# Attention's shift rows copied in one run, and routed rows gathered per block in token order: two changes to a fused attention and expert kernel

## Chip, cores and metric
The kernel runs on one core of a Trainium2 chip. The metric is the device time in microseconds (us) of one execution, the median of several runs. Engines: PE is TensorE, PEld its weight loads, DVE VectorE, ACT ScalarE, POOL GpSimd, SP SyncE.

## The reference, cut to what matters
```python
x = x + attention(layernorm(x), ctx)       # x: 4 x 512 x 512; ctx: 4 x 512 x 256; 16 heads of 32
x = x + experts(layernorm(x))
# attention: two softmaxes over one key axis of 512 columns (496 "main" and 16 "dca"), added
s = q @ k.T * HD ** -0.5;  p = softmax(s);  ctx = p @ v
# experts: 2048 tokens, 7 routed experts of which each token takes its best two, and one shared expert
_, ids = top_k(gate + gate_bias, 2);  probs = softmax(gate at ids)
u = xt @ Wup + bup;  g = silu(u @ Wgate + bgate) * u;  eo = g @ Wdown + bdown      # per expert
out = sum over the two experts of probs * eo + shared(xt)
```

## The kernel before
Everything runs in one launch, as five stages that hand over with a barrier of all engines: `project` (queries, keys, values), `attend`, `output` (output projection, second layernorm, routing, first half of the shared expert), `routed`, `late` (second half of the shared expert, the sum of the parts). Products are made of float16 high and low halves. Each engine's instructions stand in an order written by hand, and semaphores tie the engines together.

**attend.** The 64 pairs of batch and head are worked in 16 groups of four, in 19 periods that overlap three groups: in period p group p is `new`, p-1 is `now`, p-2 is `old`. All eight PSUM banks are taken: four for plain scores (a_psS), two for transposed scores (a_psT), one for values (a_psO), and one (a_psX) that holds in turn the maxima turned into rows, the denominators, and the dca values.
- `scores(p, i)` (L992) makes the scores of four heads for one tile of 128 queries; `maxima(p, i)` on DVE (L933, L934) takes their negated maxima. There is one set of banks, so scores i+1 wait for maxima i.
- `max_rows(p)` (L999) turns the maxima of a group into rows in a_psX, and ACT's `max_row(n)` (L879) copies the two shift rows of one head beside its queries. It waits until `scaled_dca` has read a_psX.
- `scores_t(w, k)` (L1009) makes a transposed tile with the shift added in the product; two of them (a pair) fill a_psT and ACT's `exps` (L890) turns them into p_t. A head has two pairs, a group eight; the next pair waits for the exps of the one before.
- `four` (L1016) is called by `values(gr, k)`, `sums`, `third_sums`, `last_sums` (the denominators in a_psX) and `dca`. `sums` overwrites a_psX and so waits for all four copies of L879; it also waits for POOL's `p_sums` (L843).
- DVE's `turned_sums` (L939), `inverses` (L945, L948), `scaled_dca` (L957), `main_inverse` (L952), `scaled_main` (L962) finish the old group.
- In periods 2 to 13 ACT also scales one piece of an expert's weights (`scale_half`, L208), after the exps of head 2 of `now` and ahead of those of head 3.

Before the change the order within a period puts two of the four copies after head 3's pairs of one period and two between head 0's pairs of the next. DVE takes maxima 1 and 2, then the denominators, then maxima 3. SP also writes 38 blocks of zeros into xs_dram here (L816).

**output.** PE makes the projection per token tile, DVE the residual and the normalised rows xn2 (16 tiles kept in SBUF), PE the router's logits. DVE then works out, in a chain of small instructions, the place of each token in a list sorted by expert (`slot`, L1429): 36 blocks of 128 rows in use with this input, padded to NBLK = 38. POOL waits for it and scatters the 16 tiles twice into xs_dram, 32 indirect DMAs (L1241), and waits until all have landed. Meanwhile PE makes the shared expert's `up`, `gate`, `down` for the first 1024 tokens in two groups (L1515, 12 matmuls each), with `gated` and `gated_low` on DVE (L1353, L1357) between gate and down; DVE's `down` (L1364) writes two y buffers that SP stores.

**routed.** One step per block. `step(n)` on PE: up product of block n (12 matmuls into e_psU), half the down product of n-2, transposes of g of n-1 (e_psGT) and of u of n (e_psUT), the other half, transposes of the rows of block n+1 (e_psX, L1753), gate product of n. SP loads the rows of block n+2 from xs_dram as soon as a row buffer of two is free (L1628), the biases and the stores of y. POOL independently converts the weights of experts 2 to 7 and of the shared one: 42 halves, each one DMA of 512 KB (L183) and three passes (L193, L198, L201), two raw buffers. Its loop is rolled for experts 2 to 5; there the DMA addresses are computed and a small extra instruction (L1674) stands ahead of each load. For experts 6 and 7 and the shared one the code is unrolled.

**late.** POOL gathers the results of both experts per token (L1887), 32 indirect DMAs; DVE adds them (L1960).

Of the kernel before, what the change touches and what calls it, by code (L numbers as in the profile page):

```python
# [31 lines left out]
P = 128  # L32
B = 4
# [25 lines left out]
UNROLL = 4  # L59
E_EARLY = 2  # L60
# [26 lines left out]
def build(nc, t, out, upto=99, dbg=None):  # L87
# [17 lines left out]
    with ctx:  # L105
# [5 lines left out]
        xs_dram = dram("xs_dram", (NSLOT, D), F32)  # L111
# [13 lines left out]
        CONST = 2848 + 256 + 2 * HD * 4 + 2 * 32  # L125
# [11 lines left out]
        blk_w = const("blk_w", [P, NBLK], I32)  # L137
        ws_tile = const("ws_tile", [P, 1], F32)
# [7 lines left out]
        wo = nc.alloc_sbuf_tensor_at("wo", [P, 2, KD, D], F16, offset=WO_AT)  # L146
        V_AT = (WO_AT - V_BYTES) // 32 * 32
# [3 lines left out]
        zero = nc.alloc_sbuf_tensor_at("zero", [P, D], F32, offset=O_AT + (B - 1) * KD * 2 * S * 2)  # L151
# [22 lines left out]
        xs_zeroed = sem("xs_zeroed")  # L174
# [28 lines left out]
        def scale_half(act, raw, loaded, arrived, k, half, m, n, piece):  # L203
# [541 lines left out]
def attend(nc, t, sem, g_):  # L745

    ident_b, ones, v_all, oT_all, q_stk, k_stk, q_hi, k_hi, zero, loaded, hi_loaded = (
        g_[k] for k in "ident_b ones v_all oT_all q_stk k_stk q_hi k_hi zero stk_loaded hi_loaded".split())
# [21 lines left out]
    zeroed = sem("a_zeroed")  # L770
    CLEAR_AT = 2 * G

    with ExitStack() as ps:  # L773
# [19 lines left out]
        def _(sp):  # L793
# [5 lines left out]
            for u in range(N):  # L799
# [3 lines left out]
                n = u - CLEAR_AT  # L803
                if n == 0:
                    sp.wait_ge(zeroed, 1)
# [9 lines left out]
                if 0 <= n < NBLK:  # L815
                    sp.dma_start(g_["xs_dram"][n * P:(n + 1) * P, :], zero[:, :]).then_inc(g_["xs_zeroed"], 16)  # L816
# [6 lines left out]
        def _(pool):  # L823

            pool.memset(nm[:, :, :, :], 0.0).then_inc(s["nm0"], 1)
            pool.memset(zero[:, :], 0.0).then_inc(zeroed, 1)
            pool.wait_ge(zeroed, 1)
# [46 lines left out]
        def _(act):  # L874
# [17 lines left out]
            def hi_part(gr):  # L892
                b, c = divmod(gr, KD)
                act.wait_ge(s["o_sum"], gr + 1)
                if b == B - 1 and c == 0:
                    act.wait_ge(g_["xs_zeroed"], 16 * NBLK)
# [3 lines left out]

            for p in range(PERIODS):
# [1194 lines left out]
```

## Time and profile before
| | us |
|---|---|
| median of 3 runs (lowest, highest) | 1060.17 (1059.81, 1060.41) |
| the profiled execution | 1063.63 |
| its span, first to last instruction | 1062.0 |
| PE busy | 925.9 (87%) |
| DVE busy | 653.6 (62%) |
| POOL busy | 614.1 (58%) |
| ACT busy | 464.8 (44%) |

Times in the trace count from the start of the span. `attend` runs from 178.9 to about 463, `output` from 465, `routed` from 604 to about 985, `late` to the end. In a row, the bracket at the end tells how long the engine sat idle before the instruction and what released it. Busy time is no measure of what bounds a stage: PE's 87% is an average over stages with different limits.

### The profile page before, as it was taken

Reading aid. Unit: us, or ns where it says so; the run is one execution under the profiler, and the core shown is the slowest. Engines: PE = TensorE matmul, PEld = TensorE weight load, DVE = VectorE, ACT = ScalarE, POOL = GpSimd, SP = SyncE. Lnnn points to the kernel's source line nnn. Section 1 sums busy time; section 2 is a strip of 40 time slices with the busy share of each in tenths; the row PEclk is TensorE's granted clock in tenths of the full one; section 3 lists DMA queues with packets and bytes.
Section 4 is the critical chain, followed back from the end, with each engine's and each line's share of the span. In section 5 each row is a group of like instructions: output and inputs, shape, how many; then the busy total and the mean of one; then the engine's idle time right before and its main releaser. Section 6 shows DMA issues by size and latency. Waiting matters only on the chain. (4 is left out here: it accounts for less than half of the span.)

```text
span 1062.0 us, 17127 instructions
## 1 busy us (share of the span) xinstructions
PE 925.9 (87%) x5077; PEld 404.0 (38%) x5078; DVE 653.6 (62%) x1022; ACT 464.8 (44%) x844; POOL 614.1 (58%) x554
## 2 busy tenths in 40 slices
PE   1789894698988988879999389999999999999898
PEld 1345452111111211136644134454455444554343
DVE  5877774777877878447766145455545545443288
ACT  2365663667767777622353012322232223232440
POOL 0465556257667676443107488899899999000660
PEclk9899997599999999989999689999999999999899
DMA  7134445234444431123325754565556655444763
GB/s 262 35 103 132 137 135 168 70 134 175 146 170 166 142 110 62 51 72 134 132 83 219 278 159 159 186 198 176 177 180 198 187 175 171 119 119 179 279 198 139
DMA packets 104521, 162.31 MB, mean 153 GB/s; under 512 B 10904, under 2 KB 53912, under 8 KB 104080
## 3 DMA queue, kind: packets, MB, share of 16 engines
q1 hardware_dynamic: 90240, 115.13, 34.1%
q0 software_dynamic: 12896, 45.10, 12.2%
q10 hardware_dynamic: 1328, 1.36, 0.4%
q8 instruction: 30, 0.49, 0.2%
q14 instruction: 27, 0.22, 0.1%
HBM read 108.08 MB, written 53.48 MB: 152 GB/s over the span
## 5 line engine op out<-in xcount | busy, mean ns | idle before, releaser
L933 DVE TENSOR_REDUCE nm<-a_psS 128x4 bf16<-128x1984 f32 x64 | 142.7, 2229 | 63.8 <-PE a_psS L992 61.9
L890 ACT ACTIVATE p_t<-a_psT 128x512 f32<-128x512 f32 x256 | 138.9, 595 | 64.8 <-PE a_psT L1009 63.1
L843 POOL TENSOR_TENSOR p_sum<-p_t,p_t 128x512 f32<-128x512 f32 x64 | 81.4, 1273 | 93.6 <-ACT p_t L890 92.7
L1763 PE MATMUL e_psU<-w_exp,e_xT 128*128 x456 | 107.4, 386 | 7.6 <-issue 3.4
L1763 PE MATMUL e_psY<-w_exp,e_gT 128*128 x456 | 110.7, 379 | 0.9 <-ACT e_y L1704 0.9
L1763 PE MATMUL e_psG<-w_exp,e_uT 128*128 x456 | 106.5, 384 | 2.5 <-DVE e_uT L1718 2.5
L201 POOL TENSOR_TENSOR w_exp<-e_raw,w_exp 128x1024 f32 (+1 forms) x42 | 90.1, 2144 | 6.0 <-POOL e_raw L198 4.5
L1009 PE MATMUL a_psT<-q_stk,k_stk 98*128 98x512 f16 x256 | 85.8, 400 | 4.0 <-ACT p_t L890 1.5
L193 POOL TENSOR_TENSOR w_exp<-e_raw,ws_tile 128x1024 f32 (+1 forms) x42 | 80.2, 1909 | 6.1 <-DMA e_raw<-in_L_ffn_Wup_dram 5.2
L1690 ACT ACTIVATE e_gT<-e_psGT 128x512 f16<-128x512 f32 x38 | 22.7, 597 | 125.1 <-PE e_psGT L1753 125.1
L1745 DVE TENSOR_TENSOR e_g<-e_g,e_u 128x512 f32<-128x512 f32 x38 | 58.8, 1547 | 26.4 <-ACT e_g L1711 26.4
L1711 ACT ACTIVATE e_g<-e_g 128x512 f32<-128x512 f32 x38 | 23.9, 630 | 107.8 <-DVE e_g L1721 107.8
L1763 PEld LDWEIGHTS e_psU<-w_exp,e_xT 128*128 128x128 f16 x456 | 42.1, 99 | 71.8 <-issue 27.9
L1016 PE MATMUL a_psO<-p_t,v_all 128*32 128x512 f32 x512 | 68.8, 611 | 0.1
L1763 PEld LDWEIGHTS e_psG<-w_exp,e_uT 128*128 128x128 f16 x456 | 42.3, 99 | 54.5 <-issue 10.4
L1763 PEld LDWEIGHTS e_psY<-w_exp,e_gT 128*128 128x128 f16 x456 | 44.5, 98 | 46.6 <-issue 1.4
L1009 PEld LDWEIGHTS a_psT<-q_stk,k_stk 98*128 98x128 f16 x256 | 17.9, 97 | 111.4 <-issue 67.3
L1241 POOL DMA_INDIRECT xs_dram<-xn,slot x32 | 31.4, 980 | 48.5 <-DVE slot L1429 39.1
L1721 DVE SCALAR_TENSOR_TENSOR e_g<-e_psG,bias 128x512 f32<-128x512 f32 x38 | 26.3, 692 | 53.7 <-PE e_psG L1763 53.7
L1718 DVE TENSOR_TENSOR e_xT<-e_psX,e_xT 128x512 f16<-128x512 f32 x38 | 26.3, 691 | 50.0 <-ACT e_xT L1690 50.0
L1718 DVE TENSOR_TENSOR e_gT<-e_psGT,e_gT 128x512 f16<-128x512 f32 x38 | 26.3, 692 | 47.8 <-ACT e_gT L1690 47.8
L1485 PE MATMUL o_psY<-wo,oT_all 128*128 128x512 f16 x192 | 45.3, 388 | 6.0 <-PEq L773 6.0
(317 smaller groups left out, 1792.8 us busy)
## 6 DMA issues: line engine op xcount, KB each, us to landing
xs_dram<-zero SPq DMA_DIRECT2D x38, 256.0 KB, 5.3
e_x<-xs_dram SPq DMA_DIRECT2D x38, 256.0 KB, 4.1
bias<-in_L_ffn_bup_dram SPq DMA_DIRECT2D x38, 256.0 KB, 3.7
bias<-in_L_ffn_bgate_dram SPq DMA_DIRECT2D x38, 256.0 KB, 3.9
ys_dram<-e_y SPq DMA_DIRECT2D x38, 256.0 KB, 4.0
q_dram<-q_st SPq DMA_DIRECT2D x24, 256.0 KB, 2.9
k_dram<-k_st SPq DMA_DIRECT2D x24, 256.0 KB, 3.7
q_stk<-q_dram SPq DMA_DIRECT2D x64, 96.0 KB
```

Of the source, the lines that this page charges most:

```text
L193: pool.tensor_tensor(hi, w, ws, ALU.mult).then_inc(w_scaled, 1)
L201: pool.tensor_tensor(lo, w, hi, ALU.subtract).then_inc(split_done, 1)
L843: pool.tensor_tensor(p_sum[:, w % SUMS, :], probs(w, 0), probs(w, 1), ALU.add).then_inc(s["sum_1"], 1)
L890: act.activation(probs(w, k), psT[:, k % 2], ACT.Exp, scale=SCALE / (QS * QS)).then_inc(s["exp"], 1)
L933: dve.tensor_reduce(nm[:, i, :, 0:1].rearrange("p h o -> p (h o)"), psS[:, :, 0:NMAIN], AX.X, ALU.max, negate=True)
L1009: pe.matmul(psT[:, k % 2], k_stk[0:KR, w % SLOTS, k * P:(k + 1) * P], q_stk[0:KR, w % SLOTS, :], start=True, stop=True).then_inc(s["t_mm"], 1)
L1016: ins = pe.matmul(dst[j * HD:(j + 1) * HD, :], stationary(n), moving(n), start=first, stop=last, tile_position=(0, j * HD))
L1241: pool.indirect_dma_start(g_["xs_dram"], bass.IndirectOffsetOnAxis(ap=slot[:, k, n:n + 1], axis=0), xn2[:, n, :], None).then_inc(s["scatte ...
L1485: ins = pe.matmul(psY[n % 2][:, :], oT_all[:, b, q, x, j * P:(j + 1) * P], wo[:, y, q, :], start=(i == 0), stop=(i == len(terms) - 1))
L1718: return dve.tensor_tensor(pair[:, 1], src[:, :].rearrange("p (k n) -> p k n", n=P), pair[:, 0], ALU.subtract)
L1745: dve.tensor_tensor(g[:, :], g[:, :], u[:, j], ALU.mult).then_inc(s["g_r"], 1)
L1763: ins = pe.matmul(dst[:, :], stationary, moving, start=(k == 0 and chunks[0] == 0), stop=(k == len(terms) - 1 and chunks[-1] == KD - 1))
```

## The change
In `attend` the orders of ACT, DVE and PE within a period are written anew, and the zeroing of xs_dram is taken out (38 stores on SP, one memset on POOL, one wait on ACT).
First ACT's order, then DVE's:
```diff
+                if scored(p - 1):
+                    for h in range(G):
+                        max_row(G * (p - 1) + h)
+                pair(p - 2, TB - 1, 1)
                 for i in range(TB):
-                    for half in range(2):
-                        if scored(p - 1):
-                            exps(G * (p - 1) + i, 2 * half)
-                            exps(G * (p - 1) + i, 2 * half + 1)
-                        if i == 0 and scored(p - 1):
-                            max_row(G * (p - 1) + 2 + half)
-                        if i == TB - 1 and scored(p):
-                            max_row(G * p + half)
+                    pair(p - 1, i, 0)
+                    if i < TB - 1:
+                        pair(p - 1, i, 1)
                     if i == 1 and scored(p - 3):
                         hi_part(p - 3)
...
                 if scored(p):
                     maxima(p, 1)
+                if scored(gr):
+                    turned_sums(gr)
+                if scored(p):
                     maxima(p, 2)
                 if scored(gr):
-                    turned_sums(gr)
                     inverses(gr)
+                    scaled_dca(gr)
                 if scored(p):
                     maxima(p, 3)
                 if scored(gr):
-                    scaled_dca(gr)
                     main_inverse(gr)
                     scaled_main(gr)
```
PE's new order within a period (the conditions left out): max_rows(now), scores(new, 0), pair(old, 3, 1), values(old, 0), sums(old), scores(new, 1), pair(now, 0, 0), third_sums, pair(now, 0, 1), last_sums, scores(new, 2), values(old, 1), pair(now, 1, 0), dca(old), pair(now, 1, 1), scores(new, 3), values(old, 2), pair(now, 2, 0), values(old, 3), pair(now, 2, 1), pair(now, 3, 0). The order before had sums as the third item of eight pairs, after values 0 and 1 and three pairs, and ended with max_rows(new) and scores(new + 1, 0) ahead of the last pair.

In `output` SP stores the normalised rows as they are, in token order (16 stores of 256 KB); DVE and PE invert the map from tokens to places (at_row has 128x2048 elements, at_blk 128x608; 32 matmuls on PE after gate(1, 2)); POOL gathers the first two blocks instead of scattering. In this order: SP, POOL, DVE, PE.
```diff
+                if n:
+                    sp.wait_ge(s["xn_r"], n)
+                    sp.dma_start(g_["xn_dram"][(n - 1) * P:n * P, :], xn2[:, n - 1, :]).then_inc(s["xn_stored"], 16)
...
-            for k in range(TOP):
-                for n in range(NT):
-                    pool.indirect_dma_start(g_["xs_dram"], bass.IndirectOffsetOnAxis(ap=slot[:, k, n:n + 1], axis=0),
-                                            xn2[:, n, :], None).then_inc(s["scattered"], 16)
-            pool.wait_ge(s["scattered"], 16 * TOP * NT)
+            pool.wait_ge(s["xn_stored"], 16 * NT)
+            pool.wait_ge(s["tokens"], 1)
+            for n in range(ROWS):
+                g_["gather"](pool, n)
...
+            link(dve.tensor_scalar(in_blk_i[:, :, :], slot[:, :, :], 7, None, ALU.logical_shift_right))
+            link(dve.tensor_copy(in_blk[:, :, :], in_blk_i[:, :, :]))
+            link(dve.scalar_tensor_tensor(in_row[:, :, :], in_blk[:, :, :], -float(P), slot_f[:, :, :], ALU.mult, ALU.add))
+            for k in range(TOP):
+                dve.tensor_tensor(at_row[:, k], row[:, :].unsqueeze(1).broadcast_to([P, NT, P]),
+                                  in_row[:, k, :].unsqueeze(2).broadcast_to([P, NT, P]), ALU.is_equal)
+                link(dve.tensor_tensor(at_blk[:, k], bidx[:, :].unsqueeze(1).broadcast_to([P, NT, NBLK]),
+                                       in_blk[:, k, :].unsqueeze(2).broadcast_to([P, NT, NBLK]), ALU.is_equal))
+                dve.tensor_tensor(at_blk[:, k], at_blk[:, k], tok[:, :].unsqueeze(2).broadcast_to([P, NT, NBLK]), ALU.mult).then_inc(s["places"], 1)
             for c in range(KD):
                 gated(0, c)
                 if c:
                     gated_low(0, c - 1)
+                if c == 1:
+                    dve.wait_ge(s["places_mm"], 1)
+                    dve.tensor_copy(token[:, :], psR[:, 0:NBLK]).then_inc(s["tokens"], 1)
...
+                    for n in range(NT):
+                        ins = pe.matmul(psR[:, 0:NBLK], at_row[:, k, n, :], at_blk[:, k, n, :],
+                                        start=(k == 0 and n == 0), stop=(k == TOP - 1 and n == NT - 1))
```
In `routed` the row loads leave SP's queue and become gathers on POOL, placed between the halves of the weight conversion, whose loop is now unrolled. In this order: the gather, SP's load that goes, POOL's loop.
```diff
+        def gather(pool, n):
+            pool.indirect_dma_start(x_rows[:, n % ROWS, :], None, xn_dram,
+                                    bass.IndirectOffsetOnAxis(ap=token[:, n:n + 1], axis=0)).then_inc(row_ld[n % ROWS], 16)
...
-            def load(n, j):
-                at_least(sp, s["xT_t"], n - 1)
-                sp.dma_start(x_in[:, j], rows("xs_dram", n)).then_inc(x_ld[j], 16)
...
                         for piece in range(3):
                             g_["split_half"](pool, raw[:, half], raw_ld[half], (k - E_EARLY) * NM + m + 1, k, half, m, n, piece)
+                        for b in range(ROWS, N):
+                            if (b - ROWS) * 4 // 3 == (k - E_EARLY) * 2 * NM + 2 * m + half:
+                                pool.wait_ge(s["xT_t"], b - ROWS + 1)
+                                g_["gather"](pool, b)
                         if last and m == NM - 1:
                             continue
                         pool.wait_ge(g_["split_done"], n + 2)
-                        if not isinstance(k, int):
-                            pool.tensor_tensor(seen[:, :], ws_tile[:, :], ws_tile[:, :], ALU.add)
                         load(*((k, half, m + 1) if m < NM - 1 else (k + 1, half, 0)))
-            with pool.Fori(E_EARLY, E - 1) as k:
+            for k in range(E_EARLY, E + 1):
                 halves(k, False)
...
+            for b in range(ROWS, N):                         # after the last half
+                if (b - ROWS) * 4 // 3 >= 2 * NM * (E + 2 - E_EARLY):
+                    pool.wait_ge(s["xT_t"], b - ROWS + 1)
+                    g_["gather"](pool, b)
```
The row buffers (ROWS = 2) lie in the place of the output projection's weights, free by then.

## Rows read from the trace of the kernel before
**Rows 1.** One period of attend on DVE (timeline: start us, us, engine, line, operation)
```profile
403.64 2.22 DVE L933 TENSOR_REDUCE nm<-a_psS 128x4 bf16<-128x1984 f32 x1
...
411.54 2.23 DVE L933 TENSOR_REDUCE nm<-a_psS 128x4 bf16<-128x1984 f32 x1 [2.67 <-PE a_psS L992]
...
415.79 2.23 DVE L933 TENSOR_REDUCE nm<-a_psS 128x4 bf16<-128x1984 f32 x1
...
420.07 2.22 DVE L933 TENSOR_REDUCE nm<-a_psS 128x4 bf16<-128x1984 f32 x1
```
**Rows 2.** The same period on PE (timeline)
```profile
406.05 0.39 PE L992 MATMUL a_psS<-k_hi,q_hi 32*128 32x512 f16 x4 [0.22 <-DVE nm L934]
...
409.55 1.06 PE L1016 MATMUL a_psX<-p_sum,ones 128*32 128x512 f32 x8 [1.57 <-ACT q_stk L879]
410.55 0.60 PE L1009 MATMUL a_psT<-q_stk,k_stk 98*128 98x512 f16 x2
411.09 0.39 PE L992 MATMUL a_psS<-k_hi,q_hi 32*128 32x512 f16 x4
411.41 1.92 PE L1016 MATMUL a_psX<-p_t,ones 128*32 128x512 f32 x16
```
**Rows 3.** The same period on ACT, and two copies in a row in the first period (timeline)
```profile
191.99 1.20 ACT L879 ACTIVATE q_stk<-a_psX 2x512 f16<-2x512 f32 x2 [15.46 <-PE a_psX L999]
...
400.66 1.08 ACT L890 ACTIVATE p_t<-a_psT 128x512 f32<-128x512 f32 x2 [0.78 <-PE a_psT L1009]
401.63 1.06 ACT L208 ACTIVATE w_exp<-a_raw 128x1024 f16<-128x1024 f32 x1
402.58 1.09 ACT L890 ACTIVATE p_t<-a_psT 128x512 f32<-128x512 f32 x2
...
408.91 0.59 ACT L879 ACTIVATE q_stk<-a_psX 2x512 f16<-2x512 f32 x1
```
**Rows 4.** The end of output and the way into routed, on POOL (timeline)
```profile
598.28 0.96 POOL L1241 DMA_INDIRECT xs_dram<-xn,slot  x1 [0.30 <-issue]
604.59 1.55 POOL L183 DMA_DIRECT2D e_raw<-in_L_ffn_Wup_dram  x2 [5.35 <-POOLq L1158]
...
617.66 0.77 POOL L183 DMA_DIRECT2D e_raw<-in_L_ffn_Wgate_dram  x1 [0.45 <-issue]
```
**Rows 5.** Transposes of a block's rows in routed: blocks 0, 3 and 32 (timeline, PE)
```profile
606.88 1.12 PE L1753 MATMUL e_psX<-ident,e_x 128*128 128x128 f32 x4 [15.12 <-DMA e_x<-xs_dram]
...
637.45 0.60 PE L1753 MATMUL e_psX<-ident,e_x 128*128 128x128 f32 x4
...
916.51 0.60 PE L1753 MATMUL e_psX<-ident,e_x 128*128 128x128 f32 x4
```
**Rows 6.** Busy us (x instructions) of PE, PEld, DVE, ACT, POOL; granted clock, DMA share, GB/s
```profile
606.90:626.20 19.30, 15.47 (x57) 6.82 (x58) 5.14 (x8) 2.91 (x5) 13.44 (x13) 0.71 0.52 171
...
700.00:770.00 70.00, 68.25 (x348) 34.24 (x346) 37.26 (x44) 19.85 (x36) 62.95 (x59) 1.00 0.60 180
```
**Rows 7.** Output's routing and first shared group, on DVE (timeline)
```profile
557.33 0.18 DVE L1429 CAST slot<-slot_f 128x32 int32<-128x32 f32 x1
...
563.43 0.39 DVE L1438 TENSOR_TENSOR cmpb<-bidx,cum_a 128x228 f32<-128x228 f32 x1
...
592.74 0.69 DVE L1364 SCALAR_TENSOR_TENSOR o_y<-o_psN,o_x_again 128x512 f32<-128x512 f32 x1 [2.09 <-DMA x_dram<-o_y]
```
**Rows 8.** The first two of the eight down products of output, on PE (timeline)
```profile
570.88 5.34 PE L1515 MATMUL o_psN<-w_exp,f_gT 128*128 128x512 f16 x24
```
**Rows 9.** DMA issues: queue, operation, count, KB each, median us from issue to landing
```profile
x_dram<-o_x SPq DMA_DIRECT2D x16, 256.0 KB, 2.0
...
l_yr<-ys_dram,slot POOLq DMA_INDIRECT x32, 4.1
```
**Rows 10.** The unrolled part of POOL's weight conversion, loads 13 halves apart (timeline)
```profile
784.13 0.77 POOL L183 DMA_DIRECT2D e_raw<-in_L_ffn_Wup_dram  x1 [0.40 <-issue]
...
871.65 0.77 POOL L183 DMA_DIRECT2D e_raw<-in_L_ffn_Wsg_dram  x1 [0.30 <-POOL w_exp L201]
```

More of the change, by code:

```diff
@@ L59 @@
 UNROLL = 4
+ROWS = 2
 E_EARLY = 2
@@ L173, in build @@
         hi_loaded = [sem(f"hi_loaded{n}") for n in range(2)]
-        xs_zeroed = sem("xs_zeroed")
+        row_ld = [sem(f"rows_loaded{n}") for n in range(ROWS)]
         split_done = sem("w_split_done")
@@ L825, in _ @@
             pool.memset(nm[:, :, :, :], 0.0).then_inc(s["nm0"], 1)
-            pool.memset(zero[:, :], 0.0).then_inc(zeroed, 1)
-            pool.wait_ge(zeroed, 1)
+            pool.wait_ge(s["nm0"], 1)
             pool.memset(k_stk[K3:KR, :, :], QS).then_inc(s["sel"], 1)
@@ L1058, in _, with turned_pair @@
-            scores(0, 0)
-            for p in range(PERIODS):
-                for h in range(2 * TB):
-                    if h == 1 and scored(p):
-                        scores(p, 1)
-                    if h == 2 * TB - 1 and scored(p):
-                        max_rows(p)
-                    if h == 2 * TB - 1 and scored(p + 1):
-                        scores(p + 1, 0)
-                    if scored(p - 2):
-                        chunk(p - 2, h)
-                    if scored(p - 1):
-                        scores_t(G * (p - 1) + h // 2, 2 * (h % 2))
-                        scores_t(G * (p - 1) + h // 2, 2 * (h % 2) + 1)
-                    if h == 2 and scored(p):
-                        scores(p, 2)
-                    if h == 2 and scored(p - 2):
-                        third_sums(p - 2)
-                    if h == 4 and scored(p):
-                        scores(p, 3)
+            def turned_pair(gr, i, half):
+                if scored(gr):
+                    scores_t(G * gr + i, 2 * half)
+                    scores_t(G * gr + i, 2 * half + 1)
@@ new lines, in _ @@
+            for p in range(PERIODS):
+                new, now, old = p, p - 1, p - 2
+                if scored(now):
+                    max_rows(now)
+                if scored(new):
+                    scores(new, 0)
+                turned_pair(old, TB - 1, 1)
+                if scored(old):
+                    values(old, 0)
+                    sums(old)
+                if scored(new):
+                    scores(new, 1)
+                turned_pair(now, 0, 0)
+                if scored(old):
+                    third_sums(old)
+                turned_pair(now, 0, 1)
+                if scored(old):
+                    last_sums(old)
+                if scored(new):
+                    scores(new, 2)
+                if scored(old):
+                    values(old, 1)
+                turned_pair(now, 1, 0)
+                if scored(old):
+                    dca(old)
+                turned_pair(now, 1, 1)
+                if scored(new):
+                    scores(new, 3)
+                if scored(old):
+                    values(old, 2)
+                turned_pair(now, 2, 0)
+                if scored(old):
+                    values(old, 3)
+                turned_pair(now, 2, 1)
+                turned_pair(now, 3, 0)
@@ L1560, in _, with tokens @@
             up(0, 3)
+            def tokens():
+                pe.wait_ge(s["places"], TOP)
+                for k in range(TOP):
+                    for n in range(NT):
+                        ins = pe.matmul(psR[:, 0:NBLK], at_row[:, k, n, :], at_blk[:, k, n, :],
+                                        start=(k == 0 and n == 0), stop=(k == TOP - 1 and n == NT - 1))
+                ins.then_inc(s["places_mm"], 1)
             for c in range(KD):
@@ L1567, in _ @@
                 gate(1, c)
+                if c == 2:
+                    tokens()
             for j in range(TB):
@@ L1637, in step @@
             def step(n, j, i):
-                if not isinstance(n, int) or n + 2 < N:
-                    load(n + 2, j)
                 if live(n, -1):
```

77 lines of the change are left out of this document (31 added, 46 removed).

## The prediction
> **What bounds the kernel now.** I read the windows of busy time first, then the timeline of one stretch in each stage that the change touches, engine by engine, asking for each idle stretch what released it.
>
> In routed PE is the bound: 68.25 of 70 us busy at full granted clock, with POOL at 62.95 close behind [rows 6]. Blocks follow each other at (916.51 - 637.45) / 29 = 9.62 us [rows 5]. POOL is no part of that loop: it only has to convert weights ahead of their use. The loop's start costs more than a block: PE sits idle 15.12 us until the first rows arrive from xs_dram, since POOL issues its last scatter at 598.28, every scatter must land, and only then the stage changes and the load begins; POOL's own first load is at 604.59 [rows 4, 5]. The idle time also lets TensorE's clock fall: 0.71 granted over 606.90 to 626.20, between its two levels of 1.2 and 2.4 GHz, and four transposes take 1.12 us against 0.60 later [rows 5, 6].
>
> In attend no engine is full. DVE's maxima 0 recur every 420.07 - 403.64 = 16.43 us, with one hole of 2.67 us ahead of maxima 2 [rows 1]. Followed back: scores 1 at 406.05 wait for maxima 0; values, a pair, its exps and the fourth copy (408.91) follow; sums at 409.55 wait 1.57 us for that copy; a pair, then scores 2 at 411.09, then maxima 2 at 411.54 [rows 1 to 3]. From there DVE runs without a hole to the next maxima 0. That ring is the period.
>
> **Attend.** The copies leave this ring. The new one runs through PE and ACT. Prices, from starts of successive rows: four() 1.00, a pair 0.54, scores 0.32, from a product to its reader 0.45 [rows 1, 2]; on ACT exps to scale 0.97, scale to exps 0.95, exps to copy 1.11, copy to copy 0.61 (two take 1.20), last copy to sums 0.64 [rows 2, 3]. From sums PE runs seven four() (sums, third, last, values 1, dca, values 2, values 3), five pairs and three scores up to the pair that ends head 2: 7.00 + 2.70 + 0.96 = 10.66. Then nothing on PE helps: 0.45, exps, scale (0.97 + 0.95), exps of head 3, four copies (1.11 + 3 x 0.61), 0.64 to sums. Sum 10.66 + 5.95 = 16.61. In the periods without a scale piece PE's next pair starts when the first exp is done, so 0.97 + 0.95 becomes 0.54 + 0.05 + 0.45: 15.73. DVE would allow less: sums to turned_sums about 4.5 us, and from there denominators and maxima 2 and 3, 2.27 each, with some 2 us of small work to the next max_rows, which starts at about 12.5 against 11.8 that DVE allows; it is no bound. So twelve periods gain -0.18 each, two gain 0.70: +0.8. In the fill the sums of the first group come about 3 us sooner (no exps between copies); in the drain they wait for the last exps and p_sum as now and values 1 comes behind them, which gives about 3 back. Attend: **+1**, between -4 and +5, since 0.2 us in a step counts twelve times. The 38 zero stores and the memset are worth nothing: no row of the ring waits for SP. If ACT's scale were not in the ring this part would give -9.
>
> **Output.** POOL's 32 scatters and their landing go. In their place: three small DVE steps (0.2 each, as the cast of 0.18), twice 128x2048 at 2.3 (a reduction of 1984 takes 2.23) and four of 608 elements; 228 take 0.39, so 0.16 + 608 x 1.0 ns = 0.8 [rows 1, 7]. Together 8.4 us ahead of the first gated(). It isn't all hidden: DVE now ends group 0 at 563.43, 7.4 before PE wants it at 570.88 [rows 7, 8]. And DVE then waits for tokens, which PE makes only after gate(1, 2), at 570.88 - 2.6 = 568.3 plus 32 matmuls of 38 columns. No row shows that form; weight loads bound it, somewhere between 0.06 and 0.1 us each, so 2 to 3.2; I take 2.7. The copy, and then gated 2 and 3 with three gated_low, 3.4 us, end at 574.6: PE's down products start **3.7** later. DVE's down follows, now from about 585, its pace set by the two y buffers; with no scatters on the DMA engines a store lands in 2.0 to 2.7 (2.0 for x1's stores) [rows 9], so the last y is out near 600 and routed starts at about 602.3, PE at once because the first two blocks lie ready. Before: 606.88. That is **-4.6** (bounds -2 and -6). A shorter idle time, 6 us for 15, may save part of the slow clock's price: -2 of 0 to -4. Together -6.6. The 16 xn stores stand behind loads on SP's queue and cost nothing while SP is ahead; uncovered, 0.4 each.
>
> **Routed.** Here the change gives back. POOL gets the gathers, and they stand in a queue with the weight work: four halves, three gathers, per three blocks. A half in unrolled form takes (871.65 - 784.13) / 13 = 6.73 [rows 10]. A gather takes 0.96 plus 0.30 before it [rows 4]; of that gap perhaps one falls together with the wait that the load behind it has anyway. So 0.97 to 1.27, and not below 0.7 if both gaps vanish; I take 1.1. Four halves and three gathers: 30.2 us, against 28.9 for three blocks of PE. A PE-bound loop becomes **POOL-bound**. The first half is done 617.66 - 604.59 - 0.45 = 12.6 after POOL's start [rows 4]; starting at 602.5, block b's gather is issued at 615 + 6.73 h + 1.1 (b - 2), h the whole part of 4 (b - 2) / 3, and lands 4.1 later [rows 9]. PE wants block 8 at 637.45 - 6.6 + 5 x 9.62 = 679.0 and gets it at 679.5; block 32 it wants at 916.51 - 6.6 = 909.9 and gets at 619.1 + 269.2 + 33 = 921.3. The lead of two blocks is used up by block 8, and **11.4** is lost by block 32; after it come the gathers without halves, and PE regains its own pace. By 0.97 the loss is 7.5, by 0.7 nothing, by 1.27 it is 16.5. Weights don't bind: expert 7's last half is done before the gather of block 31 that needs it. Late changes nothing: POOL was idle there ahead of it and ends its conversion near 930, before late wants it.
>
> The Trainium skill (SBUF — State Buffer, Who interferes with whom) has a rule that speaks against the move from SP's queue to POOL's: descriptors of a DMA issued from GpSimd can't be written while DVE holds the port that they share. This trace shows nothing of it: POOL's loads, written the same way, take 0.77 throughout [rows 10].
>
> **Sum.** Attend +1, start -6.6, pace +11.4: **+5.8**. The profiled execution took 1063.63 with a span of 1062.0; its span would be 1067.8. The runs' median is 3.5 below that execution, 1060.17; carried over, **1066**.
>
> **Rivals.**
> 1. The gathers keep up: each costs under 0.85, or lands in 3 us. For: the gap may be absorbed; PE's lead is two blocks. Against: 32 in a row never come closer than 1.27. Then -6.6 + 1 + at most 3, or 1055 to 1058. Chance 0.25.
> 2. Attend's ring is shorter than I make it, because steps overlap that I add (copies on two rows, four() after four() 0.93): 15.7 in all periods, -9; with the pace loss 1057. Against: exps, scale and exps stand in one queue. Chance 0.12.
> 3. The gathers are slower beside DVE than the scatters, which ran while DVE was half idle: each delayed by one DVE instruction of 0.69. Then 30.2 becomes 32.3 for three blocks, 20 more by block 32: 1080 or somewhat less. It decides from the point where a gather takes over 1.5 us. The loads on the same queue keep 0.77 beside a busy DVE, which speaks against it [rows 10]. Chance 0.10. By the rule of the page above this is the case that comes about.
> 4. The parts cancel: a loss of 5 in pace and a start at 601, no more than 2 from before. Chance 0.08.
>
> **Numbers.** My forecast, 1062 to 1073 by its own bounds, has 0.45. A measurement of this kernel tells some 0.2%, 2.1 us, from no change. Faster: rivals 1 and 2 nearly whole, 0.32. Same: rival 4, edges of 1 and of the forecast, 0.16. Slower: the rest, 0.52. The range goes from 1055 to 1075: it leaves out most of rival 3 and the far edge of 1.
>
> **What would show it.** In routed: PE idle ahead of e_psX, released by the gather's DMA, at every third block from 8 on, about 1.3 us per three blocks; POOL without a hole from its start to about 935; blocks 10.05 apart up to 32, 9.6 after. In attend: the sums wait for the copy that ACT makes last, periods of 16.6 and, twice, 15.7. In output: the first down product at 574.6, DVE idle before the token copy, PE's idle stretch at the change of stage near 6.5 us. I am wrong if POOL has holes in routed (then the pace isn't its), if the gather's interval is under 0.85, or if attend ends more than 4 us from where it did.

## The result and the profile after

The changed kernel takes 1067.03 us (median of 4 runs, 1065.92 to 1067.74), the kernel before 1059.99 beside it: 1.0069 times as long, 95% interval 1.0056 to 1.0082. It is slower by 7, where 6 were forecast, and inside the range. The sum came out partly by luck: its first two terms were off by 4.8 and by -3.8 us, and the third had the wrong reason, as is shown below.

The starts of a few PE instructions divide the two profiled executions into stages. (The profiled execution of before was 3.5 above its own median, that of after lies at its median, so these differences add up to +2.7 where the medians differ by 7. The span forecast for the changed kernel was 1067.8; the profiled one is 1064.7.)

| | before | after | difference made there | forecast |
|---|---|---|---|---|
| output's first product (attend's end) | 465.06 | 470.84 | +5.8 | +1 |
| block 0's transposes | 606.88 | 604.22 | -8.4 | -4.6 |
| block 3's transposes | 637.45 | 631.44 | -3.4 | -2 |
| block 32's transposes | 916.51 | 920.74 | +10.2 | +11.4 |
| first product of late | 987.71 | 991.70 | -0.2 | 0 |
| end of span | 1062.0 | 1064.7 | -1.3 | 0 |

**Attend.** The timeline of PE in the kernel after, two of the waits ahead of sums and what follows the first, answers to [rows 2]:

```profile
293.12 1.86 PE L1019 MATMUL a_psX<-p_sum,ones 128*32 128x512 f32 x8 [1.06 <-ACT q_stk L878]
294.91 0.61 PE L995 MATMUL a_psS<-k_hi,q_hi 32*128 32x512 f16 x4
295.45 1.03 PE L1012 MATMUL a_psT<-q_stk,k_stk 98*128 98x512 f16 x2
...
327.80 1.07 PE L1019 MATMUL a_psX<-p_sum,ones 128*32 128x512 f32 x8 [1.06 <-ACT q_stk L878]
```

Both wait the same 1.06 us for the last copy. Two shorter waits, for exps ahead of two pairs, stand before it in each such period, here ahead of the sums at 311.23:

```profile
306.46 0.79 PE L1012 MATMUL a_psT<-q_stk,k_stk 98*128 98x512 f16 x2 [0.56 <-ACT p_t L889]
...
308.30 0.88 PE L1012 MATMUL a_psT<-q_stk,k_stk 98*128 98x512 f16 x2 [0.49 <-ACT p_t L889]
```

After the wait at 293.12 the same eight products take 1.86 us instead of 1.07, scores 0.61 against 0.39 and a pair 1.03 against 0.60. The windows of busy time after two such waits (columns as in [rows 6]) say why:

```profile
293.10:298.10 5.00, 4.98 (x28) 0.77 (x32) 2.36 (x2) 2.32 (x5) 4.20 (x4) 0.66 0.61 193
311.20:316.20 5.00, 4.97 (x40) 1.07 (x44) 2.81 (x3) 3.26 (x6) 4.66 (x4) 1.00 0.58 198
```

PE does 28 instructions at a granted clock of 0.66 where 40 fit at 1.00; from 293.40 to 296.40 the clock granted is 0.50, the lower of its two levels (1.2 and 2.4 GHz). Nothing in the order of work differs between the two stretches. From sums to sums a period takes 16.57 (forecast 16.61) where the clock holds, and 18.1 in the three where it falls; the two periods without a scale piece take 15.81 (forecast 15.73).

**Output and the start of routed.** Timeline of PE and DVE after, with the place in the table of DMA issues that answers to [rows 9]:

```profile
564.78 2.29 DVE L1454 TENSOR_TENSOR at_row<-row_f,in_row 128x2048 f16<-128x2048 f32 x1
566.99 0.78 DVE L1456 TENSOR_TENSOR at_blk<-bidx,in_blk 128x608 f16<-128x608 f32 x1
...
574.27 0.97 PE L1596 MATMUL o_psR<-at_blk,at_row 128*128 128x38 f16 x32
575.08 2.75 PE L1546 MATMUL o_psY<-f_uT,w_exp 128*128 128x512 f16 x12
575.27 0.20 DVE L1466 CAST token<-o_psR 128x38 int32<-128x38 f32 x1 [0.95 <-PE o_psR L1596]
578.81 5.34 PE L1546 MATMUL o_psN<-w_exp,f_gT 128*128 128x512 f16 x24 [0.97 <-DVE f_gT L1376]
...
600.97 0.69 DVE L1383 SCALAR_TENSOR_TENSOR o_y<-o_psN,o_x_again 128x512 f32<-128x512 f32 x1 [1.08 <-DMA x_dram<-o_y]
```
```profile
x_dram<-o_y SPq DMA_DIRECT2D x8, 256.0 KB, 2.3
x_rows<-xn_dram,token POOLq DMA_INDIRECT x38, 3.8
```

The token products take 575.08 - 574.27 = 0.81 us, 25 ns each, where I had 2.7. The first down product is 108.0 us behind output's first product instead of 105.8, so the added work costs 2.2 and not 3.7.

**Routed.** Transposes of blocks 0, 3, 5, 32 and 37 on PE, POOL's first and last gathers, and PE's waits between 640 and 920:

```profile
604.22 1.09 PE L1786 MATMUL e_psX<-ident,x_rows 128*128 128x128 f32 x4 [4.53 <-PEq L1174]
631.44 0.60 PE L1786 MATMUL e_psX<-ident,x_rows 128*128 128x128 f32 x4
651.66 0.66 PE L1786 MATMUL e_psX<-ident,x_rows 128*128 128x128 f32 x4 [1.27 <-DMA x_rows<-xn_dram,token]
920.74 0.66 PE L1786 MATMUL e_psX<-ident,x_rows 128*128 128x128 f32 x4 [0.57 <-DMA x_rows<-xn_dram,token]
968.27 0.60 PE L1786 MATMUL e_psX<-ident,x_rows 128*128 128x128 f32 x4
```
```profile
614.84 1.06 POOL L217 DMA_INDIRECT x_rows<-xn_dram,token  x1 [0.17 <-issue]
615.89 0.78 POOL L185 DMA_DIRECT2D e_raw<-in_L_ffn_Wgate_dram  x1
...
923.82 1.05 POOL L217 DMA_INDIRECT x_rows<-xn_dram,token  x1
925.17 0.95 POOL L217 DMA_INDIRECT x_rows<-xn_dram,token  x1 [0.30 <-issue]
931.28 0.94 POOL L217 DMA_INDIRECT x_rows<-xn_dram,token  x1 [5.16 <-PE e_psX L1786]
```
```profile
PE e_psX L1786 <- DMA x_rows<-xn_dram,token: 7.0, 5, 2.2
PE e_psGT L1786 <- DVE e_g L1778: 3.2, 4, 1.1
```

PE now waits for gathers. POOL has no hole of more than 0.3 us from 612 to 925, and the first gather that waits for PE (931.28) comes when the halves are done. Blocks 3 to 32 are (920.74 - 631.44) / 29 = 9.98 us apart; (968.27 - 920.74) / 5 = 9.51 after that.

The second of these waits is new in part: before, PE waited 1.1 us for g in this stretch. DVE's last step of g, a product of two SBUF tiles, takes 0.69 us where it is quickest. In the four cases where it starts while POOL issues a gather, it ends only after that gather, the load behind it and the first pass of the next half, 3.25 to 3.72 us later. Timeline of DVE, POOL and PE at the longest:

```profile
774.02 1.07 POOL L217 DMA_INDIRECT x_rows<-xn_dram,token  x1 [0.17 <-issue]
774.62 3.72 DVE L1778 TENSOR_TENSOR e_g<-e_g,e_u 128x512 f32<-128x512 f32 x1 [0.69 <-ACT e_g L1744]
...
775.88 1.91 POOL L195 TENSOR_TENSOR w_exp<-e_raw,ws_tile 128x1024 f16<-128x1024 f32 x1
...
778.39 0.66 PE L1786 MATMUL e_psGT<-ident,e_g 128*128 128x128 f32 x4 [1.10 <-DVE e_g L1778]
```

Without a gather ahead of the load the longest is 3.09 in the kernel before, and PE waits at most 0.4 behind it. So a gather reaches PE by two ways: its rows come late, and g comes late.

### The profile page after: what moved, and what is told of

The parts are those of the page before. It is cut to its first block and busy times, and to the rows that moved or that the text cites. A ratio compares the mean times of both kernels' runs of the same rounds, so it can differ in the third digit from the quotient of the medians.

```text
span 1064.7 us, 16869 instructions
## 1 busy us (share of the span) xinstructions
PE 928.7 (87%) x5109; PEld 403.8 (38%) x5110; DVE 658.9 (62%) x1034; ACT 465.9 (44%) x844; POOL 619.2 (58%) x537
## 5 line engine op out<-in xcount | busy, mean ns | idle before, releaser
L1012 PE MATMUL a_psT<-q_stk,k_stk 98*128 98x512 f16 x256 | 87.2, 404 | 17.4 <-ACT p_t L889 15.7
L203 POOL TENSOR_TENSOR w_exp<-e_raw,w_exp 128x1024 f16<-128x1024 f32 x42 | 90.3, 2150 | 3.5
L217 POOL DMA_INDIRECT x_rows<-xn_dram,token x38 | 43.0, 1131 | 78.8 <-DVE token L1466 50.7
L195 POOL TENSOR_TENSOR w_exp<-e_raw,ws_tile 128x1024 f16<-128x1024 f32 x42 | 80.0, 1905 | 4.1 <-DMA e_raw<-in_L_ffn_Wup_dram 3.0
L1778 DVE TENSOR_TENSOR e_g<-e_g,e_u 128x512 f32<-128x512 f32 x38 | 56.3, 1481 | 26.4 <-ACT e_g L1744 26.4
L1012 PEld LDWEIGHTS a_psT<-q_stk,k_stk 98*128 98x128 f16 x256 | 18.1, 97 | 111.3 <-ACT p_t L889 64.2
```

The source lines that it names most:

```text
L195: pool.tensor_tensor(hi, w, ws, ALU.mult).then_inc(w_scaled, 1)
L203: pool.tensor_tensor(lo, w, hi, ALU.subtract).then_inc(split_done, 1)
L1012: pe.matmul(psT[:, k % 2], k_stk[0:KR, w % SLOTS, k * P:(k + 1) * P], q_stk[0:KR, w % SLOTS, :], start=True, stop=True).then_inc(s["t_mm"], 1)
L1778: dve.tensor_tensor(g[:, :], g[:, :], u[:, j], ALU.mult).then_inc(s["g_r"], 1)
```

## Experiments

All runs were timed beside the kernel before on the same chip (medians of 1059.1 to 1060.0 there); kernels of different runs are compared by their ratios.

**Each half of the change alone.** First attend's new order, with the scatters and the zero stores kept:

> The kernel before with the new orders of attend on ACT, DVE and PE, zero stores, scatter and row loads as before. Theory: these orders alone cost what the trace of the changed kernel shows for attend, 5.8 us (470.84 against 465.06 at the first product of output): +1.2 by longer fill, steady part and drain, and 4.6 by three periods of 18.1 us in which PE works at the lower clock. So 1066, between 1062 and 1068 by the number of such periods. Rival: the slow periods come from something in the other part of the change (no zero stores, so less on the DMA engines), then 1061 and periods of 16.57 throughout.

Then the other half: attend in its old order, in output and routed the token copies and gathers:

> The changed kernel with attend's three orders as before; gathers, token map and no zero stores kept. Theory: start of routed earlier by 8 against the kernel before and clock regained 3, pace loss 10, late -1: 1059 to 1062 by the trace's terms, 5 to 6 less than the changed kernel. Periods of 16.43 without slow ones. Rival: as above, slow periods here too, by the missing zero stores: 1065.

Measured: attention alone 1064.48, ratio 1.0041 (1.0021 to 1.0060); gathers alone 1061.60, 1.0014 (0.9995 to 1.0032). Together that is 1.0055, the lower edge of the interval of the whole change. So attention, worth +1 in my sum, costs something, while the cost of the gathers is not clear of noise; that attention costs the more is likely, but the two intervals overlap. The zero stores have no part in the slow periods: attention alone keeps them and has such periods, the gathers alone leave them out and have none among the scaled ones. With gathers alone every scaled period of attend is 16.43, block 0 stands 133.2 us behind output's first product (141.8 before, 133.4 after), and blocks 3 to 32 take 289.45 (279.06 before, 289.30 after): the start and the pace belong to the gathers alone. With attention alone these last take 277.99, but the twelve scaled periods take 17.00 to 17.07 each, none 16.57 and none 18.1. Three windows of one such period, and the products around the wait, in attention alone:

```profile
288.00:292.00 4.00, 2.83 (x18) 0.89 (x14) 3.65 (x5) 3.53 (x7) 3.44 (x4) 0.99 0.43 160
292.00:296.00 4.00, 3.99 (x21) 0.51 (x20) 1.25 (x2) 3.23 (x6) 3.62 (x4) 0.59 0.39 138
296.00:300.00 4.00, 4.00 (x36) 0.81 (x32) 3.08 (x4) 2.17 (x4) 3.22 (x3) 1.00 0.69 235
```
```profile
309.38 1.94 PE L1022 MATMUL a_psO<-p_t,v_all 128*32 128x512 f32 x8
311.33 1.56 PE L1022 MATMUL a_psX<-p_sum,ones 128*32 128x512 f32 x8
```

Here the clock falls in every scaled period, a little earlier: values 0 take 1.94 instead of 1.06, which uses up the wait behind them, so a fall costs 0.5 and not 1.5. One order, two patterns, for nearly the same total.

**Another spacing of the gathers.** Two lines of the changed kernel:

```
-  if (b - ROWS) * 4 // 3 == (k - E_EARLY) * 2 * NM + 2 * m + half:
+  if (b - ROWS) * 6 // 5 == (k - E_EARLY) * 2 * NM + 2 * m + half:
```

> The changed kernel with one number changed: gather b stands after half 6/5 (b - 2) in place of 4/3 (b - 2). Theory (POOL's queue sets the pace): six halves and five gathers take 40.4 + 5.4 = 45.8 us, against 48.1 for five blocks of PE, so the rows come in time, POOL waits for PE instead, and the 10.2 us between blocks 3 and 32 go: 1057. Weights come in time still: 36 halves are done when block 30 is turned, and expert 7 starts at block 31. Rival 1: the gathers land late for another reason (DMA), then nothing changes, 1067. Rival 2: the weights are late now and PE waits for them instead, 1060 to 1067.

Measured: 1060.00, ratio 1.0007 (0.9986 to 1.0028), 0.62% or 6.6 us less than the changed kernel, and 3 more than I expected. Blocks 3 to 32 take 281.97. PE waits for no gather any more; it is POOL that waits, so it has time left. What PE still waits for is g:

```profile
POOL x_rows L217 <- PE e_psX L1786: 9.0, 7, 2.0
...
PE e_psGT L1786 <- DVE e_g L1778: 3.2, 5, 1.1
```

Ahead of a gather stand now 6/5 halves per block and not 4/3, so POOL has to do only 6/5 x 6.73 + 1.1 = 9.2 us for a block: less than PE's 9.62. With 4/3 it is 10.1. The weights are still there in time. That blocks 3 to 32 don't come back to 278 to 279 fits the waits for g: 2.7 to 3.2 us in the four versions with this spacing, 0.3 to 1.1 in three without gathers in routed's loop (the kernel before, attention alone, and the last of the two that load rows on SP).

**The same with attend's old order.**

> Attention as in the kernel before; token copies and gathers as in the changed kernel, but with gather b behind half 6/5(b-2) instead of 4/3(b-2), so that the gathers are spread over more of POOL's halves. If POOL's pace is what the gathers cost, and attend's new order a separate loss of 4 to 6: block 3 to block 32 takes 282 to 284 us as with the new attend and this ratio (gathers with the old ratio took 289.5), and the time is 1052 to 1056, 4 to 7 under the kernel before. Rival, that the pace only became better with the new attend because routed started later against the loads: blocks 3 to 32 take 288 or more and the time stays at 1060 to 1062.

Measured: 1055.22, ratio 0.9944 (0.9926 to 0.9961), the first version that beats the kernel before; blocks 3 to 32 take 281.60. The cure doesn't hang on attend. Between the ratios of the two versions with this spacing lies 0.6%, the price of attend's new order once more.

**No gathers on POOL.** On the version with gathers alone, rows of blocks 2 to 37 loaded by SP. This kernel leaves out which token's row a block gets, it reads the same 256 rows over and over, so it serves for its time alone:

```
+  if live(n, -2):
+      sp.wait_ge(s["xT_t"], n + 1)
+      sp.dma_start(x_in[:, j, :], g_["xn_dram"][j * P:(j + 1) * P, :]).then_inc(sp_ld[j], 16)
```

> Attention and the token copies as with the gathers alone, but blocks 2 to 37 take their rows by a plain load on SP's queue, 256 KB as before, from the first 256 rows, with no gather on POOL (which token's row a block gets is left out; blocks 0 and 1 still gather). If the 10 us that blocks 3 to 32 lose are POOL's time for issuing gathers between its halves: these blocks take 279 to 281 us as in the kernel before, POOL's splits end earlier, and the time is 1050 to 1053. Rival, that rows arrive late by their transfer (landing beside the weight loads and the stores) or that PE's own order is what is slower: blocks 3 to 32 take 286 or more and the time stays at 1058 to 1062.

Measured: 1065.55, ratio 1.0061 (1.0039 to 1.0083), and blocks 3 to 32 in 291.88: on the rival's side, in time beyond it, and yet for a third reason. From the timeline of SP and PE and from the waits of this run:

```profile
679.83 0.42 SPq L1671 DMA_DIRECT2D x_rows<-xn_dram  x1
...
686.66 0.66 PE L1772 MATMUL e_psX<-ident,x_rows 128*128 128x128 f32 x4 [1.62 <-DMA x_rows<-xn_dram]
```
```profile
PE e_psX L1772 <- DMA x_rows<-xn_dram: 13.7, 11, 2.0
```

I had put the load at the end of SP's step, behind the biases' wait for g and the y store. The kernel before has it at the step's start, a whole block earlier. With 5 us for a landing of 4.2 in the median, 11 of the 28 transposes in that stretch wait. The same three lines moved to the start of the step:

> As the run with plain row loads on SP, but each load at the start of SP's step instead of its end, as the kernel before has it. There the loads were issued a block later than in the kernel before (679.83 for the transposes of 684.9, some 5 us for a landing of 4.2 median, against some 14 us), and PE waited 13.7 us for them between 640 and 920. If that place was the reason: no waits for x_rows, blocks 3 to 32 in 279 to 281 us, and the time 1050 to 1053, so that what the gathers cost is POOL's time. Rival, that the rows' own transfer is slower from the token-ordered array: waits for x_rows remain and the time stays above 1058.

Measured: 1050.57, ratio 0.9905 (0.9885 to 0.9925), blocks 3 to 32 in 278.35, and no row of the waits names x_rows:

```profile
PE e_psU L1782 <- POOL w_exp L203: 0.7, 1, 0.7
PE e_psGT L1772 <- DVE e_g L1764: 0.3, 1, 0.3
```

So the 10 us of pace are the gathers' time on POOL. That it isn't the transfer of rows rests on two runs together: this one, whose plain load is another transfer than a gather (4.1 us to landing in the median, 3.8 for the gathers of the changed kernel), and the one with the other spacing, where the same gathers make no row late. Some of the time may reach PE by way of g, for which it waits only 0.3 here.

**Does the clock fall because PE has holes?** In a scaled period of the changed kernel PE waits three times ahead of the sums: 0.56 and 0.49 us for exps ahead of two pairs, 1.06 for the copy. The first try fills the last of them (values 0 computed twice):

> The changed kernel with values 0 of each group computed twice on PE (the second overwrites the first), 1.0 us more of PE work in the 1.06 us in which PE waits for the copies ahead of the sums. Theory (PE's idle stretches in the new order let the clock fall in some periods): with that hole filled the granted clock stays at 1.00 in all steady periods, they last 16.57 each, and the run takes 4 to 5 us less, 1062. Rival: the slow periods aren't due to idle time on PE; then they stay, and it takes 1067 or slightly more.

Measured: 1066.78, ratio 1.0072 (1.0054 to 1.0089). The wait ahead of the sums is down to 0.2 at most, and four periods of 17.7 to 17.8 remain. The theory fails in this form: the longest hole alone is not what counts. But it counts for something: the mean granted clock is 0.958 to 0.962 in the six executions, and 0.946 to 0.950 in three of the changed kernel's four (0.963 in the fourth, the profiled one). The second try adds the same and works at the pairs too:

```
+  def again(dst, gr):
+      w = G * gr + 2 if dst is psX else G * gr + 3
+      pe.matmul(dst[:, :], k_stk[0:KR, w % SLOTS, 0:P], q_stk[0:KR, w % SLOTS, :], start=True, stop=True)
...
   if scored(new):
       scores(new, 0)
+  if scored(old):
+      at_least(pe, s["o_main"], old)
+      again(psO, old)
   turned_pair(old, TB - 1, 1)
...
+  if scored(now) and scored(old):
+      pe.wait_ge(s["o_dca"], old + 1)
+      again(psX, now)
   turned_pair(now, 2, 1)
```

> The changed kernel with PE's three holes in the last part of each period filled: values 0 computed twice ahead of the sums, and one transposed-scores product more ahead of the pair of head 2 and of the pair of the old head 3; all of it is written over by the products that follow. If the granted clock falls because of these holes, it stays at 1.00 through attend, no period takes 17 or 18, all are at 16.6 to 16.8 and the time is 1061 to 1064. Rival, that the falls do not hang on the holes: periods of 17 to 18 remain and the time is 1066 to 1069.

Measured: 1066.97, ratio 1.0059 (1.0042 to 1.0076). Two windows that answer to the first two of attention alone, and PE's timeline with what is left of the waits:

```profile
288.00:292.00 4.00, 3.39 (x23) 0.97 (x22) 3.44 (x5) 3.34 (x7) 2.63 (x4) 1.00 0.17 56
292.00:296.00 4.00, 3.55 (x26) 0.77 (x26) 2.07 (x2) 3.88 (x8) 3.92 (x3) 1.00 0.24 71
```
```profile
305.72 0.39 PE L1049 MATMUL a_psX<-q_stk,k_stk 98*128 98x512 f16 x1
...
307.11 0.79 PE L1012 MATMUL a_psT<-q_stk,k_stk 98*128 98x512 f16 x2 [0.56 <-ACT p_t L889]
...
308.94 0.88 PE L1012 MATMUL a_psT<-q_stk,k_stk 98*128 98x512 f16 x2 [0.17 <-ACT p_t L889]
...
311.87 1.06 PE L1019 MATMUL a_psX<-p_sum,ones 128*32 128x512 f32 x8 [0.20 <-ACT q_stk L878]
```

Of the holes one is still 0.56, since the filler at 305.72 stands a pair too early to fill it; the other two are 0.17 and 0.20. That is enough: the clock holds, and every scaled period takes 16.76 to 16.79. The gain doesn't come: the filler lengthens each period by 0.22, the first sums stand 1.8 later (211.16 for 209.35), and attend ends at 470.92 as it did with the falls (470.84). The clock part of the expectation held, the time was the rival's.

**The scale piece a head earlier**, on the changed kernel:

```
-  if n is not None and i == 2:
+  if n is not None and i == 1:
```

> The changed kernel with ACT's scaling of the early expert half one head earlier (behind the exps of head 1 instead of head 2), where ACT had holes of 0.26 to 1.77 us. If the scaling's 1.06 us sits in the ring of exps, transposes and copies that closes each period, periods with a scaling fall from 16.6 (or 17.1) to 15.7 to 16.2, some ten of them, and the time to 1058 to 1062. Rival, that the ring is already bounded elsewhere (PE's own work, or the same scaling now delays the exps of head 2): periods stay at 16.5 or above and the time at 1065 to 1068.

Measured: 1060.81 (12 runs), ratio 1.0005 (0.9995 to 1.0016). The time is the one I expected and the periods are not: 16.48, against 16.57. What it brought is the clock: no period of this run shows a fall. What it didn't bring is shown by the timelines of PE, ACT and POOL:

```profile
302.91 0.79 PE L1012 MATMUL a_psT<-q_stk,k_stk 98*128 98x512 f16 x2 [0.29 <-ACT p_t L889]
...
307.46 1.06 PE L1019 MATMUL a_psX<-p_sum,ones 128*32 128x512 f32 x8 [1.61 <-POOL p_sum L842]
```
```profile
301.09 3.32 ACT L889 ACTIVATE p_t<-a_psT 128x512 f32<-128x512 f32 x6
304.44 2.42 ACT L878 ACTIVATE q_stk<-a_psX 2x512 f16<-2x512 f32 x4
```
```profile
304.94 1.04 POOL L200 TENSOR_SCALAR a_raw<-a_raw 128x1024 f32<-128x1024 f32 x1
306.06 1.26 POOL L842 TENSOR_TENSOR p_sum<-p_t,p_t 128x512 f32<-128x512 f32 x1
```

The releaser of the sums has changed. ACT's copies are done at 306.86, but the sums go at 307.46, for now POOL's last p_sum is later: the exps before it were done at 304.4, and it stands behind a piece of the weight split. One wait has taken the place of another, 0.6 behind it.

**Both cures together.**

> The changed kernel with both: the scaling one head earlier and gather b behind half 6/5(b-2). If the two losses are apart and each is cured by its own edit: some 7 less by the pace (1060.0 with it alone) and some 5 less by the periods, 1053 to 1057. Rival, that the scaling's place brings nothing: 1059 to 1061.

Measured: 1053.32, ratio 0.9934 (0.9918 to 0.9950). One fall of the clock is left in its profile (a period of 17.98), and blocks 3 to 32 take 281.11. The two gains add up.

**POOL's piece behind the p_sum**, on that version:

```
-  if n is not None and i >= 2:
-      low(n, i - 1)
+  if n is not None and i == 3:
+      low(n, 1)
+      low(n, 2)
```

> The version with the scale piece a head earlier and gather b behind half 6/5(b-2) (1053.3), with one more edit: both of POOL's split pieces stand behind the p_sum of the period's last head, not one ahead of it. With the scale moved, the sums waited 1.61 us for POOL's p_sum, which began at 306.06 behind a piece of 1.04 though its exps were done at 304.4, while ACT's copies ended at 306.86. If that wait is what holds the scaled periods at 16.48: they fall to about 15.9 (sums then behind the copies), attend ends some 6 earlier, and the time is 1046 to 1050. Rival, that another step is as late (POOL's halves now late for the next load, DVE, or a clock that falls in the shorter period): periods stay at 16.4 or above, or falls of the clock appear, and the time is 1052 to 1056.

Measured: 1045.03 (1044.46 to 1046.29), ratio 0.9870 (0.9854 to 0.9887), the fastest version that computes everything. From the timelines of PE and POOL:

```profile
320.15 1.07 PE L1020 MATMUL a_psX<-p_sum,ones 128*32 128x512 f32 x8 [1.06 <-ACT q_stk L879]
```
```profile
317.91 1.28 POOL L842 TENSOR_TENSOR p_sum<-p_t,p_t 128x512 f32<-128x512 f32 x1
319.42 1.04 POOL L200 TENSOR_SCALAR a_raw<-a_raw 128x1024 f32<-128x1024 f32 x1
```

The sums wait for the copy again, the scaled periods take 15.93 (the first 15.77), none shows a fall (one comes behind them, at 444), and output's first product comes at 458.27, 6.8 ahead of the kernel before. Attend's new order is the better one, once two queued pieces of weight work are out of its ring: with the same spacing of gathers the old order is at 0.9944. The same two moves in the old order were not tried.

## Why the prediction was right, and where it wasn't

**Attend: +1 forecast, within -4 to +5; +5.8 in the profiled executions.** The ring was read rightly: 16.57 for 16.61, 15.81 for 15.73, the last copy as the releaser of sums, the first sums 3.0 us earlier (209.35 for 212.39). Part by part, from first to last sums: eight periods at 16.57 for 16.43, +1.1; the two without a scale piece -0.8; the fill -3.0; the last period 13.76 for 11.62, +2.1; three periods at 18.1, +5.0; the first at 17.48, +1.1; 0.3 more comes behind the last sums. (For the two without a scale piece I had -1.4, but the second of them took 15.99 before, not 16.43.) The step that failed is the price list: I took each duration from a row at full clock and added them, and never asked what the new pattern of holes does to the clock. I asked that of the start of routed, where the fall of the clock is plain in [rows 6], and not here. By the test that I set, attend ending more than 4 us from where it did, this part was wrong. The remark that without ACT's scale in the ring it would give -9 was half right: with the scale moved alone periods are 16.48, because I had not priced POOL's p_sum, whose queue is next; with that moved too they are 15.93 and attend ends 6.8 earlier than before the change.

**Output: -4.6 forecast; -8.4.** The DVE steps were right (2.29 and 0.78 for 2.3 and 0.8, 8.1 in all for 8.4). The token products were mis-sized, 0.81 for 2.7, which with the shorter wait makes 1.5 of the difference. The first down product was forecast for 574.6 and stands at 578.8, of which 5.8 are attend's. The stores land in 2.3, within the 2.0 to 2.7 taken, and the last y at 600.97 is 595.2 without attend's 5.8, where I had 600. From the first down product to block 0's transposes it is 25.4 us, 27.7 forecast (602.3 - 574.6), 36.0 before. PE is idle 4.5 ahead of them, where I had 6.5, so the shift to the next stage is shorter than I took.

**Clock at the start: -2 of 0 to -4; -3.4.** Within its bounds, but by luck: the reason given, a shorter idle time, is not borne out. With attention alone PE idles 15.05 us ahead of block 0, as before, and blocks 0 to 3 take 27.46; with values 0 twice and with the holes filled it idles 4.6 and 4.8, and they take 30.04 and 30.56, where the kernel before took 30.57. So the profile of before has a slow start that the profile of attention alone, with the same idle time, doesn't have. That this is most of the 3.5 by which it lies above its median is likely, not shown.

**Pace: +11.4 within 0 to 16.5; +10.2.** This carried the sum and held. In the five versions with 4/3 halves a block, block 32 stands 315.4 to 316.5 us behind block 0, whether blocks 0 to 3 took 27.0 or 30.6 of them (309.6 before; 921.3 - 602.3 = 319.0 by the forecast): POOL sets it. A cycle of four halves and three gathers is 30.14 (its first gather at 645.60, 675.76 and 705.88; 30.2 forecast), and (30.14 - 4 x 6.73) / 3 = 1.07 for a gather, 1.1 assumed; the load behind a gather follows it without a gap, as in the rows at 614.84. The shape was only roughly right: the first wait comes at block 5, not 8, since PE went through blocks 0 to 3 in 3.4 us less than before, 1.4 more than I allowed for, and so used up the lead sooner; and the waits are fewer and longer than one of 1.3 in each three blocks (seven us in five of them). I also had all of the loss come by late rows, and 3.2 us of PE's waits are for g, which the sum leaves out.

**Rivals.** The first (gathers keep up) fell: they don't at 4/3 halves a block, but they do at 6/5, and I took that ratio as given. The second (a shorter ring, 15.7 in all periods) fell; two more edits bring 15.93. The fourth (the parts cancel) fell for the whole change; for the gathers alone, at 1.0014, it holds. The third, that gathers get slow beside a busy DVE: 28 gathers take 32.7 us between 640 and 920, 1.17 each where the last ones, alone, take 0.94. That is 0.1 to 0.5 in one gather, with 1.40 the longest, under 1.5; ten of the 28 take 1.3 or more, each the first of POOL's cycle of three, and whether it is DVE that stretches them isn't shown. The Trainium skill (SBUF — State Buffer, Who interferes with whom) says that of DVE and GpSimd the one that issues first can hold the ports they share for its whole instruction, and that a DVE instruction with two SBUF inputs contends with a GpSimd instruction that reads SBUF. What fits the second here is a loss on DVE's side: its product of g takes up to 3.72 us instead of 0.69. That cost is in none of my rivals.

## What to carry over

When a PE-bound loop gets its rows through an engine that has other queued work, count that engine's time for one block by the ratio at which the two are interleaved, and look whether that ratio is free: 6/5 instead of 4/3 made some 7 us. Look also at what else that engine holds up: here DVE's product ended only with POOL's string of work, and PE waited up to 1.1 us behind it. When one piece is taken out of a ring, price the queue of every engine in it, since the next wait stood only 0.6 us behind the one removed: two small moves of weight work made a loss of 6 into a gain of 7. And a sum of durations taken at full clock is a lower bound only.

## What was unexpected in the hardware

The granted clock falls inside attend's new order, though PE is not idle for longer than in the old one. Holes in one scaled period ahead of the sums, by the profiles: before 0.22 and 1.57 (no fall) [rows 2]; changed kernel 0.56, 0.49 and 1.06 (falls); values 0 twice 0.56, 0.49 and at most 0.2 (falls); filled 0.56, 0.17 and 0.20 (none); scale a head earlier 0.29 and 1.61 (none, and one in the version with both cures). One wait of 1.6 is borne, with one exception; two holes near 0.5 within 2 us go with the falls, whatever the wait behind them. That this pattern is the cause is an inference from six programs, not shown by itself. Whether every scaled period falls (17.06) or three in twelve (18.1) differs between the changed kernel and its version with the other spacing of gathers, whose attend is the same instruction by instruction.

The mean granted clock of all timed executions, not of the profiled one alone, agrees:

| | executions | clock |
|---|---|---|
| changed kernel | 4 | 0.946, 0.949, 0.950, 0.963 (the profiled one) |
| attention alone | 6 | 0.942 to 0.955 |
| other spacing, new attend | 6 | 0.947 to 0.953 |
| values 0 twice | 6 | 0.958 to 0.962 |
| holes filled | 6 | 0.965 to 0.973 |
| scale a head earlier | 12 | 0.964 to 0.969 |
| gathers alone, old attend | 6 | 0.965 to 0.969 |

Three falls give 0.963 in the changed kernel's profile, a fall in every scaled period 0.948 with the other spacing. So the clock probably fell more often in the three other executions of the changed kernel than in the one shown, and one program falls seldom at one time and often at another; what sets that is open. The Trainium skill (TensorE: Matmul & The Clock Gate, A second HAM failure mode: psum-queue depth-cycling) tells of such a swing between both levels when PE idles briefly and often between groups of products. The trace agrees: 0.50 over 293.40 to 296.40 and 1.00 over 296.80 to 299.80, in one period.

Products with few columns were cheap: 32 with 38 columns each in 0.81 us, weight loads included, where I had put the lower bound at 2.
